# A vision tower on one core: weights and image patches laid out before the launch, one DMA per group

### What is the reference?

```python
patches = x.reshape(B, C, Hp, PH, Wp, PW).transpose(0, 2, 4, 1, 3, 5).reshape(B, Hp * Wp, C * PH * PW)
h = einsum('bnp,ep->bne', patches, tok_W) + tok_b            # 512 tokens, 768 -> 192
h = h + linear_attention(layernorm(h))                       # 12 heads, exp features through omega
h = h + moe_32(layernorm(h))                                 # 4 groups of 8 experts, 2 x 2 picked, 192 -> 768 -> 192, gelu
h = h + softmax_attention(layernorm(h))                      # 12 heads, rotated q and k
h = h + moe_8_and_shared(layernorm(h))                       # w1, w3, w2 and a shared expert, inner 128, silu
```

### What does the change do?

Before the launch, the host lays every input out as the program reads it (`laid_out`): patches already in columns, the token weight and the last layer's weights already turned, biases already repeated on 128 rows, and each expert's three pieces in one row per partition. `dram` then holds nine arrays in place of 32. On the chip the turns, regroupings and copies of stage 1 go, as do those of `omega`, `b1` and the last layer's weights. Each group of inputs is one DMA with 128 rows (32 for `expert_rows`): `patches` one per token tile (393 KB), `tok_w` (590 KB) and the constants (559 KB) on ACT's queue, `attn0_rows` (313 KB), `attn0_w` (786 KB), `attn1_in`, `route_in`, `expert_rows`, four experts of 1.18 MB and `ffn1_in` (2.65 MB) on SP's. The embedding of a tile waits for that tile's patches alone. The last layer's weights have a place of their own and are issued without a wait.

```diff
+def laid_out(i):
+
+    a = {}
+    x = i["x"].reshape(NIMG, NCH, SIDE, PATCH, SIDE, PATCH).transpose(1, 3, 5, 0, 2, 4).reshape(KP, P, NT, P)
+    a["patches"] = packed(x.transpose(1, 2, 0, 3))
+    a["tok_w"] = packed(i["L0_tok_W"].T.reshape(KP, P, D).transpose(1, 0, 2))
...
+    w1 = i["L0_ffn_W1"]
+    w1_tail = w1[:, DA:D].reshape(NE, DB, 2, HID // 2).transpose(0, 2, 1, 3).reshape(NE, P, HID // 2)
+    w2 = i["L0_ffn_W2"].reshape(NE, KH, P, D).transpose(0, 2, 1, 3).reshape(NE, P, KH * D)
+    a["experts"] = np.ascontiguousarray(np.concatenate([w1[:, 0:DA], w1_tail, w2], axis=2))
...
         @block.sync
         def _(sp):
-            xv = dram["x"].rearrange("b c (hp hh r) w -> c hh b hp (r w)", hp=SIDE, hh=2)
-            for c in range(NCH):
-                for hh in range(2):
-                    sp.dma_start(x_in[hh * SEQ:(hh + 1) * SEQ, c, :], xv[c, hh]).then_inc(x_in_dma[c], 16)
-            sp.dma_start(cst[:, P:NCONST], consts[:, P:NCONST]).then_inc(const_dma, 16)
...
+            for t in range(NT):
+                sp.dma_start(patchesT[:, t].rearrange("p k n -> p (k n)"), dram["patches"][:, t * KP * P:(t + 1) * KP * P]).then_inc(x_in_dma[t], 16)
+            sp.dma_start(attn0_rows[:, :], dram["attn0_rows"]).then_inc(attn0_rows_dma, 16)
+            sp.dma_start(attn0_w[:, :], dram["attn0_w"]).then_inc(attn0_dma, 16)
+            sp.dma_start(attn1_in[:, :], dram["attn1_in"]).then_inc(attn1_dma, 16)
+            sp.dma_start(route_in[:, :], dram["route_in"]).then_inc(route_dma, 16)
+            sp.dma_start(expert_rows[:, :], dram["expert_rows"]).then_inc(route_dma, 16)
 
             def load_expert(e, u, done):
 
-                one = bass.ds(e, 1)
-                w1d = dram["L0_ffn_W1"][one, :, :].rearrange("a d m -> (a d) m")
-                sp.dma_start(w1[:, u, :], w1d[0:DA, :]).then_inc(done, 16)
-                sp.dma_start(w1_tail[0:DB, u, :], w1d[DA:D, 0:HID // 2]).then_inc(done, 16)
-                sp.dma_start(w1_tail[DB:P, u, :], w1d[DA:D, HID // 2:HID]).then_inc(done, 16)
-                sp.dma_start(w2[:, u], dram["L0_ffn_W2"][one, :, :].rearrange("a (c p) d -> p (a c) d", p=P)).then_inc(done, 16)
+                sp.dma_start(expert_w[:, u, :], dram["experts"][bass.ds(e, 1), :, :].rearrange("a p n -> (a p) n")).then_inc(done, 16)
...
         @block.scalar
         def _(act):
-            act.dma_start(ident, consts[:, 0:P]).then_inc(ident_dma, 16)
-            act.dma_start(wtok[:, 0, :], dram["L0_tok_W"][0:DA, :]).then_inc(wtok_dma, 16)
-            act.dma_start(wtok[0:DB, 1, :], dram["L0_tok_W"][DA:D, :]).then_inc(wtok_dma, 16)
+            act.dma_start(wtokT[:, :, :].rearrange("p k e -> p (k e)"), dram["tok_w"]).then_inc(wtok_dma, 16)
+            act.dma_start(cst[:, :], consts).then_inc(const_dma, 16)
+            act.wait_ge(const_dma, 16)
...
-            pe.wait_ge(wtokT_sb, KP // 2)
-            pe.wait_ge(patches_act, NCH)
-            pe.wait_ge(patches_dve, NCH)
-            for t in range(NT):
-                if t == 3:
-                    pe.wait_ge(h_ready, 1)
+            pe.wait_ge(wtok_dma, 16)
+            for t in range(NT):
+                pe.wait_ge(x_in_dma[t], 16)
                 for k in range(KP):
-                    last = nc.tensor.matmul(ps[:, t % 3, 0:D], patchesT[:, k, t * P:(t + 1) * P], wtokT[:, k, :],
+                    last = nc.tensor.matmul(ps[:, t, 0:D], patchesT[:, t, k, :], wtokT[:, k, :],
                                             start=(k == 0), stop=(k == KP - 1))
                 last.then_inc(embed_mm, 1)
...
+            dve.wait_ge(const_dma, 16)
+            dve.wait_ge(attn0_rows_dma, 16)
+            dve.tensor_tensor(omega_bd[:, :].rearrange("p (h f) -> p h f", f=HD), omega_raw.rearrange("p (h f) -> p h f", f=HD),
+                                   const("headblock").unsqueeze(2).to_broadcast([P, P // HD, HD]), ALU.mult).then_inc(omega_sb, 1)
```

More of the change, by code:

```diff
@@ L113, in shape_constants, with columns, rows_of, by_parity @@
     return c
+def columns(w, twice=False):
+    out = np.zeros((P, 2, w.shape[1]), np.float32)
+    out[:, 0], out[0:DB, 1] = w[0:DA], w[DA:D]
+    if twice:
+        out[DB:P, 1] = w[DA:D]
+    return out
+def rows_of(v):
+    return np.broadcast_to(v[None, :], (P, v.shape[0]))
+def by_parity(v):
+    return np.repeat(v.reshape(NPAIR, 2, HD).transpose(1, 0, 2).reshape(2, D // 2), SEQ, axis=0)
+def packed(*parts):
+    return np.ascontiguousarray(np.concatenate([np.asarray(a, np.float32).reshape(a.shape[0], -1) for a in parts], axis=1))
@@ L155, in vit_tower @@
         xnT = sb("xnT", [P, 2, TOK])
[L157 to L165, removed]
         qkT0 = sb("qkT0", [P, 3, TOK])
@@ L242, in vit_tower @@
         ps = es.enter_context(nc.psum_tensor("ps", [P, 8, BANK], F32))
[L245 to L250, removed]
+        x_in_dma = [sem(f"x_in_dma{t}") for t in range(NT)]
+        wtok_dma, const_dma, attn0_rows_dma, attn0_dma, attn1_dma = sem("wtok_dma"), sem("const_dma"), sem("attn0_rows_dma"), sem("attn0_dma"), sem("attn1_dma")
+        pads_zeroed = sem("pads_zeroed")
         embed_mm = sem("embed_mm")
@@ L318, in rounds @@
             return tiles
[L320 to L352, removed]
         block = es.enter_context(nc.Block())
@@ L372, in _ @@
[L372 to L379, removed]
@@ L518, in turned_tokens @@
                     act.copy(xnT[:, :, t * P:(t + 1) * P], ps[:, 2 * t + 1, 0:2 * P].rearrange("p (c n) -> p c n", c=2)).then_inc(xnT_sb, 1)
-            act.wait_ge(x_in_dma[1], 32)
-            regroup_channel(act.copy, 1).then_inc(x_by_col_ready[1], 1)
-            for n in range(0, 2 * NCH, 2):
-                act.wait_ge(patches_mm, n + 1)
-                patch_job(act.copy, n).then_inc(patches_act, 1)
             turned_tokens(0)
-            act.wait_ge(attn0_dma, 16 * ATTN0_LOADS)
+            act.wait_ge(attn0_rows_dma, 16)
             for c in range(3):
@@ L741, in _ @@
             last.then_inc(logits_mm, 1)
-            for c in range(KH):
-                last = nc.tensor.transpose(ps[:, 5, c * NE:(c + 1) * NE], b1_rows[:, c * P:(c + 1) * P], ident[0:NE, 0:NE])
-            last.then_inc(b1T_mm, 1)
             pe.wait_ge(chosen_ready, 1)
```

209 lines of the change are left out of this document (69 added, 140 removed), and 3 rows, old and new, of the table _INS.

### What does the profiler show before the change?

The page is one execution under the profiler, slowest core; times in us unless marked ns, Lnnn a source line. Parts: engine busy times, 40 slices in busy tenths (PEclk is TensorE's granted clock), DMA queues, the critical chain, the costliest instruction groups (busy, mean ns, idle before and its releaser), DMA issues.

```text
span 373.8 us, 7645 instructions
## 1 busy us (share of the span) xinstructions
PE 311.9 (83%) x2722; PEld 259.5 (69%) x2723; DVE 160.6 (43%) x466; ACT 116.1 (31%) x317; POOL 85.6 (23%) x95
## 2 busy tenths in 40 slices
PE   0686868963599999999999999998568778699994
PEld 0484457943499989999999999997444567535553
DVE  0244184367445333333333333211095994673553
ACT  1121342423033333333333333342271434421110
POOL 3011020000424434444444444432022200000000
PEclk9998886885599999999999999999696959889998
DMA  7753998010118999999999999980500000000001
GB/s 147 162 157 60 298 293 209 6 56 1 33 46 254 291 254 266 270 290 279 288 272 281 281 284 285 269 249 17 173 2 2 2 2 2 0 1 3 0 0 42
DMA packets 57397, 54.43 MB, mean 146 GB/s; under 512 B 11449, under 2 KB 51174, under 8 KB 57360
## 3 DMA queue, kind: packets, MB, share of 16 engines
q1 hardware_dynamic: 53728, 49.60, 47.8%
q0 software_dynamic: 3264, 3.69, 3.9%
q10 hardware_dynamic: 368, 0.66, 0.9%
HBM read 53.78 MB, written 4.26 MB: 155 GB/s over the span
## 4 chain that ended last, share of the span: by engine, by line
PE 68%; DVE 19%; DMA 5%; issue 4%; ACT 2%; SPq 1%; DVEq 0%; POOL 0%; POOLq 0%
PE ps L816 18%; PE ps L784 13%; PE ps L789 8%; DMA early<-in_x 4%; PE ps L901 3%; PE ps L889 3%; PE ps L774 3%; PE ps L700 2%; PE ps L633 2%; PE ps L892 2%; PE ps L692 2%; PE ps L766 1%; PE ps L720 1%; DVE probs L1216 1%; PE ps L641 1%
## 5 line engine op out<-in xcount | busy, mean ns | idle before, releaser
L570 ACT ACTIVATE turned<-ps,b1T 128x128 f32<-128x128 f32 x204 | 56.2, 374 | 107.9 <-issue 61.7
L816 PE MATMUL ps<-w,turned 128*128 128x192 f32 x408 | 72.0, 327 | 0.0
L816 PEld LDWEIGHTS ps<-w,turned 128*128 128x128 f32 x408 | 65.5, 190 | 0.2
L478 POOL DMA_INDIRECT qkT<-xn_rows,row_ids x34 | 35.2, 1035 | 93.6 <-DVE row_ids L1101 92.7
L784 PE MATMUL ps<-fexp,w 128*128 128x128 f32 x408 | 52.5, 280 | 0.7 <-issue 0.7
L784 PEld LDWEIGHTS ps<-fexp,w 128*128 128x128 f32 x408 | 51.1, 196 | 1.0 <-issue 1.0
L490 POOL DMA_INDIRECT y_picks<-fexp,row_ids x34 | 35.3, 1038 | 44.3 <-issue 28.4
L1184 DVE COPY fexp<-ps 128x192 f32<-128x192 f32 x34 | 12.2, 358 | 46.7 <-PE ps L816 39.9
L789 PE MATMUL ps<-fexp,w_tail 64*128 64x128 f32 x408 | 31.9, 289 | 0.0
L1101 DVE TENSOR_TENSOR row_ids<-ps,cst 128x2 uint32<-128x2 f32 x34 | 5.4, 159 | 53.7 <-PE ps L774 52.5
L789 PEld LDWEIGHTS ps<-fexp,w_tail 64*128 64x128 f32 x408 | 25.4, 187 | 4.2 <-issue 0.2
(11 more groups left out here) (225 smaller groups left out, 418.6 us busy)
## 6 DMA issues: line engine op xcount, KB each, us to landing
w<-in_L_ffn_W SPq DMA_DIRECT2D x34, 576.0 KB
w<-in_L_ffn_W SPq DMA_DIRECT2D x34, 384.0 KB
w_tail<-in_L_ffn_W SPq DMA_DIRECT2D x68, 96.0 KB
early<-in_x SPq DMA_DIRECT2D x6, 256.0 KB
early<-in_L_ffn_w SPq DMA_DIRECT2D x3, 512.0 KB
qk_padT<-y_picks SPq DMA_DIRECT2D x4, 384.0 KB, 4.9
early<-in_L_ffn_w SPq DMA_DIRECT2D x3, 256.0 KB
qkT<-xn_rows,row_ids POOLq DMA_INDIRECT x34
```

The costliest lines, as they stand in the source:

```text
L478: pool.indirect_dma_start(out=x_rows[:, x_u, :], out_offset=None, in_=xn_rows, in_offset=bass.IndirectOffsetOnAxis(ap=row_ids[:, u % STEPS ...
L570: last = act.activation(hidden[:, u % 2, c, :], ps[:, 2 + 2 * (u % 2) + c // 3, (c % 3) * P:(c % 3 + 1) * P], ACT.Gelu, bias=b1T[:, c, bas ...
L816: last = nc.tensor.matmul(ps[:, 6 + u % 2, 0:D], hidden[:, u % 2, c, :], w2[:, u % RING, c, :], start=(c == 0), stop=(c == KH - 1))
```

### What were the times without the change?

| what | value |
|---|---|
| median of 3 runs | 382.11 us (381.52 to 382.65) |
| profiled execution: its time | 375.67 us |
| its span, first to last instruction | 373.8 us |
| busy: PE, DVE, ACT, POOL | 83%, 43%, 31%, 23% |
| mean granted TensorE clock | 0.906 |

### Faster or slower?

The edit saved 3.6% of the run time.

Timed beside each other, the changed kernel took 364.13 us (median of 4, 363.62 to 367.31) and the kernel before 382.38 us (median of 4, 381.52 to 386.16): ratio 0.9639, 95% interval 0.953 to 0.9749. The prediction was 369.6, with a range of 364.0 to 376.2. Both kernels were timed again beside the experiments. Over all of these executions the medians are 367.5 us (16 executions, 362.59 to 369.53) and 384.0 us (61, 374.1 to 390.31), 16.5 us apart. A ratio given here leaves out executions more than 1.5% above the fastest of their kernel, and the kernel before has a few near 375; where that matters, medians of all executions are given.

The account below looks back on a forecast made before the run. The first 30 us (load, turn, regroup, embedding), TensorE-busy expert tiles, and hand-offs in attention and routing were taken as bounds. 12.9 - 1.3 + 0.2 + 0.7 = 12.5 us gave 369.6 us for the median, range 364 to 376.2.

Parts of the forecast that it names:

- The start: Loads and embedding at the kernel's start: moments end at 18.44 us instead of 31.36, a gain of 12.9 us.
- the slow matmuls: First embedding matmuls run at a low clock without the turns ahead of them, costing 2.0 us, bounds 0 and 8.05.
- The rival that the embedding would run at full speed from its first matmul: Embedding at the start: no slow matmuls, so the sum becomes 14.5 and the time 367.6 us; chance 0.08.
- the turns themselves sped up: At the old start, TensorE's turns went from 228 to 138 ns each ahead of the embedding, so the 2.0 us stay.
- The table load: ScalarE's square-root table load, 1.28 us, comes behind the moments and delays `rstd`: a loss of 1.3 us.
- The turn of `omega`: This turn stood on the path from 35.38 to 35.57 us; removing it gains 0.2 us.
- The tiles: Expert tiles stay at 4.62 us each, TensorE busy throughout with the same matmuls: nothing gained.
- the rival that larger pieces would starve them: Expert loads fall behind in the tiles, making the kernel slower, 391 us at 240 GB/s; chance 0.04 for slower.
- The other seven experts' turns and ScalarE's copies: Between the layers, they lay beside VectorE's sums, so removing them gains nothing.
- The bias product: Between the layers, it follows the copy of `combT` directly, its sum ending at 271.2 instead of 271.92: gain 0.7 us.
- move the median by the same amount: Whole kernel: the sum against the profiled 375.67 us also applies to the timed median of 382.11 us.
- plus or minus 3 us for the clock: Stages behind the start come some 12 us earlier and meet the clock's falls elsewhere, worth plus or minus 3 us.

Follow-up runs that it names:

- experiment 8: The changed kernel with six matmuls on a constant tile ahead of TensorE's first wait: 364.47 us.
- experiment 7: The kernel before with the last layer's weights loaded already turned, so no turns or copies for them between the layers: 379.99 us.
- experiment 1: The kernel before, without an edit: median 381.64 us of 12 executions, its profiled execution 384.00 us.
- experiment 2: The kernel before with each expert loaded in one DMA from the merged layout: 383.64 us, ratio 1.0104 to the kernel before.
- experiment 6: The changed kernel with the last layer's weights again turned and copied between the layers: 371.41 us.
- experiment 4: The changed kernel with a first square root behind ScalarE's wait for the constants, to load the function table early: 363.52 us.
- experiment 12: The changed kernel, without an edit, as neighbour of other runs: 368.10 us beside 384.62 for the kernel before.
- experiment 5: The changed kernel again, without an edit: 367.98 us beside 384.12 for the kernel before; its profiled execution took 367.82 us.
- experiment 9: The changed kernel with SP's loads of the picked rows held back until `comb` is turned: 367.65 us.
- experiment 3: The changed kernel with each expert loaded in four DMAs from the original layout again: 368.51 us.

### Why was the prediction right, and where it was short?

**The start** was right in mechanism and nearly in size. The moments gain 13.8 us, forecast 12.9. The loads came sooner (188 GB/s in the first 5 us and 410 behind, where 122 and 307 were taken), so TensorE began 1.6 us earlier than forecast; the slow matmuls cost 2.7 us in this execution, forecast 2.0, and experiment 8 shows that they do. For the loads a page would have been nearer than the rows: the Trainium skill, "Perfetto Trace Analysis", Roofline, puts what one core's 16 DMA engines can move together at about 435 GB/s. This trace agrees: 410 from 5 to 12 us at a share of 1.03, and at its fullest 442 from 24 to 30 us at 1.05, 2% above that.

**The turns as a warm-up.** The rival that the embedding would run at full speed from its first matmul is refuted. The Trainium skill, "TensorE: Matmul & The Clock Gate", Part 4 (PE-mode transpose), says that transposes don't bring the full clock. The traces agree with that in some executions and not in others. Behind turns alone the embedding took 8.05 us in three profiles, the one of the earlier trace rows among them, and 10.54 in a fourth (experiment 7). Between the layers the clock rose during the first turns in the earlier trace rows, and stayed at 0.50 through all of them in experiments 1, 2 and 6. So the prediction's "the turns themselves sped up" is right for the execution that it was read from, and doesn't hold for every one; what decides it stays open. That the removed turns had warmed TensorE, and that the 2.0 us are therefore a loss, is right for three of the four profiles with the old start.

**The table load** cost 1.3 us, as forecast, and experiment 4 takes it back. **The turn of `omega`** gained its 0.2. **The tiles** gained nothing, and the rival that larger pieces would starve them is refuted: the DMA share fell to 0.80, and TensorE is busy throughout.

**Between the layers** lies the step that failed: "The other seven experts' turns and ScalarE's copies lay beside VectorE's sums, for which ScalarE waited 1.41 us at 279.98: nothing." It was priced from one execution in which the clock had risen at 269 us. In the other profiles that have the turns there (experiments 1, 2 and 6) the clock is still at 0.50, TensorE's turns outlast VectorE's sums, and `rstd` waits behind the last copy: 2.5 us instead of nothing. The bias product, forecast at 0.7, is worth 0.34 in the profiled pair, where in the one execution it ran at about the full clock and in the other at half; at 0.50 in both kernels it is worth 1.7 to 1.8. So the term of the gap was 0.4 in the pair of profiles and 4.2 where the clock is low, and **"move the median by the same amount"** fails with it: the profiled execution of the kernel before was shorter than all but 2 of its 61 timed ones.

The other stages between the 384.00 us execution of the kernel before and the changed kernel's 367.82 us add up as follows, from the table: start 13.9 us, from there to the end of the tiles 1.9, bias sum 1.2, second attention 2.5, and 3.2 lost behind it, together 16.3. The 1.9 lie in the first attention and the routing: from the first turn of gathered rows to the last matmul the tiles take 162.85 us in the one and 162.93 in the other, waits for weights included. The first two vary by 1 to 2 us from execution to execution, as the start of the embedding does (22.1 to 24.5 in four profiles with the old start). The last is no part of the change, as its stages are identical: from the first projection of the second attention to the end they took 90.5, 94.9 and 95.5 us in three profiles with the new start, as the clock had it there (0.88, 0.84 and 0.82; experiments 12, 5 and 9):

```profile
270.20:360.70 90.50, 75.32 (x609) 48.39 (x608) 54.92 (x137) 23.50 (x37) 4.15 (x4) 0.88 0.02 5
```

```profile
270.90:365.80 94.90, 79.08 (x610) 52.65 (x608) 54.96 (x137) 23.85 (x37) 4.15 (x4) 0.84 0.02 5
```

```profile
270.00:365.50 95.50, 81.57 (x609) 53.83 (x608) 55.09 (x137) 23.79 (x37) 4.15 (x4) 0.82 0.02 5
```

The forecast's plus or minus 3 us for the clock was thus about right. The gain was put 4 us too low for the median. The predicted 369.6 still stands 2 us from the median of all executions, 367.5, and part of that nearness is luck: it was taken from a median of 382.11, and over all executions the kernel before has 384.0, from which the same sum would give 371.5. The first set of runs came out at 364.13, just above the lower end of the range (364.0) and below the 365.5 to 373.5 that the forecast had for itself.

### What carries over to other kernels?

Work that a profile shows as hidden is hidden at the clock of that execution. Before pricing its removal at nothing, double its TensorE time and see whether the cover still holds; and look at what stands behind it in the queue of the engine that copies its results. When the profiled execution is 6 us shorter than the timed ones, get a second profile before carrying a sum over to the median. Where a change takes away what TensorE did ahead of its first matmuls, give it matmuls to do there, and put a function table's load where its engine is idle.

### What did the runs show of the hardware?

The clock fell to 0.50 behind the tiles in all of the profiles, and in all but one it stayed there through the rest of the gap between the layers (0.51 from 250 to 274 us after the change, 0.50 from 272 to 286 in experiment 1). It fell while TensorE sat idle ahead of the turn of `comb`: after the change it is 0.65 from 250 to 251 us and 0.50 from 251 on, with no matmul in either. The profile shown ahead of the prediction is the one in which it rose again within that gap, 3 us into the turns; in experiments 1, 2 and 6 TensorE turned weights there for some 14 us and the clock stayed at 0.50. The granted-clock column showed nothing of the slow first embedding: 1.00 throughout. The experts' 276 to 279 GB/s took a DMA share of 0.94 to 0.98 in four pieces (0.98 in the earlier trace rows, 0.94 in experiment 3) and 0.80 in one, in either kernel (experiment 2 for the kernel before).
